# Perceiver block on one core: the queries' high products tile by tile, and the first four key jobs context part by context part

## The diff under test

The first of the three query passes (high weights x high rows) is cut by row tiles and placed between the transposes, each piece waiting for its own tile and its own part of the weights; nine of the ten filler matmuls there go. The first four key jobs, which used the ring one after the other, each over all three context parts, now run side by side in the four banks, context part by context part, and each part waits only for its own low half. VectorE's order becomes: query lows 0 and 1, low half of the value weights, key lows 0 and 1, query low 2, key low 2, query low 3, key low 3. The transfers of the queries wait for a semaphore of their own (`q_lo_ok`).

```diff
--- before.py
+++ after.py
@@ -188,6 +188,7 @@
         w_hi_ok, w_lo_ok = sem("w_hi_ok"), sem("w_lo_ok")
         setup_ok = sem("setup_ok")
         ctx_lo_first = sem("ctx_lo_first")
+        q_lo_ok = sem("q_lo_ok")
         half_ok, bias_ok = sem("half_ok"), sem("bias_ok")
         ln_step = sem("ln_step")
         rstd_ok = sem("rstd_ok")
@@ -1001,7 +1002,7 @@
                 else:
                     sp.wait_ge(ctx_lo_first, 1)
                 sp.dma_start(raw[:, k, :], ctxt[1, :, k, :]).then_inc(raw_in[k], 16)
-            sp.wait_ge(ring_free, TT + KD)
+            sp.wait_ge(q_lo_ok, KD)
             stack_queries(sp, 0)
             stack_keys(sp, -1, 5, TT + KD + 4)
             stack_keys(sp, -1, 7, TT + KD + 15)
@@ -1152,26 +1153,48 @@
             for _ in range(14):
                 nc.tensor.matmul(scores[:, 0, :], first_ones[:, 0:P], first_ones, start=True, stop=True)
             pe.wait_ge(cst_in, 16)
-            for t in range(TT):
+
+            def first_turned(t):
                 pe.wait_ge(xn_ok, t + 1)
                 for k in range(KD):
                     mm = nc.tensor.transpose(ring[:, t, k * P:(k + 1) * P], xn[:, t, k * P:(k + 1) * P], ident)
                 mm.then_inc(ring_full, 1)
-                for _ in range(3 if t < TT - 1 else 1):
-                    nc.tensor.matmul(scores[:, 0, :], first_ones[:, 0:P], first_ones, start=True, stop=True)
-
-            def q_products(k, c, part):
+
+            def q_products(k, c, part, tiles=(0, TT)):
 
                 a, b = P3[part]
-                return nc.tensor.matmul(scores[:, c, :], w_mem[:, a, k, c * P:(c + 1) * P], (zt_hi, zt_lo)[b][:, k, :],
-                                        start=k == part == 0, stop=k == KD - 1 and part == 2)
-
+                s = slice(tiles[0] * P, tiles[1] * P)
+                return nc.tensor.matmul(scores[:, c, s], w_mem[:, a, k, c * P:(c + 1) * P], (zt_hi, zt_lo)[b][:, k, s],
+                                        start=k == part == tiles[0] == 0, stop=k == KD - 1 and part == 2)
+
+            def high_products(k, t0, t1):
+                for c in range(KD):
+                    q_products(k, c, 0, (t0, t1))
+
+            first_turned(0)
+            nc.tensor.matmul(scores[:, 0, :], first_ones[:, 0:P], first_ones, start=True, stop=True)
+            first_turned(1)
+            pe.wait_ge(w_hi_ok, 1)
+            pe.wait_ge(hi_ok, 1)
+            high_products(0, 0, 1)
+            first_turned(2)
+            pe.wait_ge(hi_ok, 2)
+            high_products(0, 1, 2)
+            pe.wait_ge(w_hi_ok, 2)
+            high_products(1, 0, 1)
+            first_turned(3)
+            high_products(1, 1, 2)
+            pe.wait_ge(hi_ok, 3)
+            high_products(0, 2, 3)
+            high_products(1, 2, 3)
+            pe.wait_ge(w_hi_ok, 3)
+            high_products(2, 0, 3)
             pe.wait_ge(hi_ok, TT)
-            for k in range(KD):
-                pe.wait_ge(w_hi_ok, k + 1)
-                for c in range(KD):
-                    q_products(k, c, 0)
-            pe.wait_ge(ring_free, TT)
+            for k in range(KD - 1):
+                high_products(k, TT - 1, TT)
+            pe.wait_ge(w_hi_ok, KD)
+            high_products(KD - 1, 0, TT)
+            pe.wait_ge(ring_free, 2 * TT)
             for c in range(KD):
                 for k in range(KD):
                     q_products(k, c, 1)
@@ -1182,10 +1205,21 @@
                     mm = q_products(k, c, 2)
                 mm.then_inc(ring_full, 1)
                 n += 1
-            pe.wait_ge(ctx_lo_first, 1)
-            pe.wait_ge(ctx_lo_ok, KC - 1)
             pe.wait_ge(w_lo_ok, KD + 1)
-            for g in range(4, 8):
+            for k in range(KC):
+                if k:
+                    pe.wait_ge(ctx_lo_ok, k)
+                else:
+                    pe.wait_ge(ctx_lo_first, 1)
+                for m, job in enumerate(FIRST[0]):
+                    _, c, part = job
+                    mm = split_mm(ring[:, m, 0:CH], [(wkv_hi[:, 0, k, c * P:(c + 1) * P], wkv_lo[:, 0, k, c * P:(c + 1) * P])],
+                                  [(ctx_hi[:, 0, k, part * CH:(part + 1) * CH], ctx_lo[:, 0, k, part * CH:(part + 1) * CH])],
+                                  first=k == 0, last=k == KC - 1)
+                    if k == KC - 1:
+                        mm.then_inc(ring_full, 1)
+            n += len(FIRST[0])
+            for g in range(5, 8):
                 if g == 7:
                     pair_scores(pe, 0, 0)
                 for m, job in enumerate(FIRST[g - 4]):
@@ -1503,7 +1537,7 @@
                     norm_rows(dve, t - 1, t - 1)
             for t in range(TT):
                 dve.wait_ge(hi_ok, t + 1)
-                zt_low(t, ring[:, t, :]).then_inc(ring_free, 1)
+                zt_low(t, ring[:, t, :]).then_inc(ring_free, 2)
             dve.wait_ge(small_in, 16 * 4)
             nc.vector.tensor_scalar(bvs[:], bvr[:], WS, None, ALU.mult)
             nc.vector.tensor_scalar(bqk[:], braw[:, 0:2, :], WS, None, ALU.mult).then_inc(bias_ok, 1)
@@ -1515,15 +1549,23 @@
                 nc.vector.tensor_tensor(ctx_lo[:, 0, k, :], raw[:, k, :], ctx_hi[:, 0, k, :],
                                         ALU.subtract).then_inc(ctx_lo_ok if k else ctx_lo_first, 1)
             dve.wait_ge(bias_ok, 1)
-            n = TT
-            for c in range(KD):
-                if c == 2:
-                    first_low(dve, wv_raw, (wkv_hi[:, 1], wkv_lo[:, 1]), KD + 1)
+
+            def query_low(c):
+                dve.wait_ge(hi_ok, TT + c + 1)
+                nc.vector.scalar_tensor_tensor(q_all[:, 1, c, :], scores[:, c, :], bqk[:, 0, c:c + 1],
+                                               q_all[:, 0, c, :], ALU.add, ALU.subtract).then_inc(q_lo_ok, 1)
+
+            n = TT + KD
+            query_low(0)
+            query_low(1)
+            first_low(dve, wv_raw, (wkv_hi[:, 1], wkv_lo[:, 1]), KD + 1)
+            for m, job in enumerate(FIRST[0]):
+                if m >= 2:
+                    query_low(m)
                 dve.wait_ge(hi_ok, n + 1)
-                nc.vector.scalar_tensor_tensor(q_all[:, 1, c, :], scores[:, c, :], bqk[:, 0, c:c + 1],
-                                               q_all[:, 0, c, :], ALU.add, ALU.subtract).then_inc(ring_free, 1)
+                lo_job(job, n % RING).then_inc(ring_free, 1)
                 n += 1
-            for g in range(4, 8):
+            for g in range(5, 8):
                 if g == 7:
                     tile_maxima(dve, 1)
                     pair_max(dve, 1)
```

## What the kernel has to compute

```python
x = x + xattn(layernorm(x), ctx_768, Wq, bq, Wk, bk, Wv, bv, Wo, bo)   # x: (8, 64, 512), ctx_768: (8, 1601, 384)
# xattn:
q = x @ Wq.T + bq                     # 512 -> 512, 16 heads of 32
k = context @ Wk.T + bk               # 384 -> 512
v = context @ Wv.T + bv
attn = softmax(einsum("bihd,bjhd->bhij", q, k) * SCALE)
out = einsum("bhij,bjhd->bihd", attn, v).reshape(B, NQ, 512) @ Wo.T + bo
# behind it: x = x + linear_attention(layernorm(x)); x = x + experts(layernorm(x)), 8 experts, top 2
```

## Where the time went without the edit

| | before |
|---|---|
| time, median of 3 runs (lowest to highest) | 718.84 us (718.70 to 719.03) |
| time of the profiled execution | 719.14 us |
| its span | 716.9 us |
| TensorE matmuls busy | 701.6 us (98%) |
| VectorE busy | 554.2 us (77%) |
| ScalarE busy | 478.2 us (67%) |
| GpSimd busy | 311.6 us (43%) |

### Its profile

How to read it: one execution, slowest core, us unless ns; L and a number is a source line. 1 busy time by engine, 2 the same in 40 slices (tenths; PEclk the granted TensorE clock), 3 DMA queues, 4 the chain that set the end, 5 groups by cost and what they waited for, 6 DMA issues and landing times.

```text
span 716.9 us, 18045 instructions
## 1 busy us (share of the span) xinstructions
PE 701.6 (98%) x7503; PEld 530.2 (74%) x7503; DVE 554.2 (77%) x904; ACT 478.2 (67%) x731; POOL 311.6 (43%) x117
## 2 busy tenths in 40 slices
PE   8999999999999999999999999999998999999998
PEld 3687888888888888888888888887876656654443
DVE  7767877878787887878787877889888888875552
ACT  5548778877887788788788878988857743111120
POOL 2007635755754575368337645744323426200000
PEclk9999999999999999999999999999999999999999
DMA  8533474345337344733543473356442103103301
GB/s 321 180 72 93 88 227 100 96 121 168 71 82 227 87 97 90 224 71 76 166 127 81 89 231 92 77 145 181 129 129 70 65 16 118 60 4 114 118 0 59
DMA packets 41183, 81.78 MB, mean 114 GB/s; under 512 B 21616, under 2 KB 21744, under 8 KB 39440
## 3 DMA queue, kind: packets, MB, share of 16 engines
q1 hardware_dynamic: 41104, 80.66, 40.8%
HBM read 38.38 MB, written 1.05 MB: 55 GB/s over the span
## 4 chain that ended last, share of the span: by engine, by line
PE 86%; DVE 7%; DMA 2%; ACT 2%; issue 1%; SPq 1%; POOL 0%; POOLq 0%
PE banks L331 69%; PE banks L1116 6%; PE banks L1145 6%; DMA ctx_raw<-in_ctxt 1%; DVE tile_mx L1431 1%; PE banks L1124 1%; DVE probs L1443 1%; PE banks L1129 1%; PE banks L547 1%; PE banks L467 1%; PE banks L530 1%; DVE kv_mem L1424 1%; ACT probs L1305 0%; SPq L365 0%; DVE q_all L710 0%
## 5 line engine op out<-in xcount | busy, mean ns | idle before, releaser
L1053 POOL TENSOR_TENSOR pp<-probs,pp 124x1664 f16<-124x1664 f32 x63 | 210.9, 3348 | 268.0 <-ACT pp L1301 268.0
L331 PE MATMUL banks<-wkv_hi,ctx_hi 128*124 128x256 f16 (+1 forms) x624 | 171.8, 275 | 0.0
L331 PE MATMUL banks<-wkv_hi,ctx_lo 128*124 128x256 f16 (+1 forms) x624 | 170.1, 273 | 0.0
L331 PE MATMUL banks<-wkv_lo,ctx_hi 128*124 128x256 f16 (+1 forms) x624 | 170.1, 273 | 0.0
L1431 DVE TENSOR_REDUCE tile_mx<-banks 124x128 f32<-124x1664 f32 x64 | 121.0, 1890 | 45.7 <-PE banks L1116 45.7
L331 PE MATMUL banks<-ctx_hi,wkv_hi 128*128 128x403 f16 x384 | 128.6, 335 | 1.0 <-DVE q_all L1523 1.0
L331 PE MATMUL banks<-ctx_hi,wkv_lo 128*128 128x403 f16 x384 | 128.4, 334 | 0.0
L331 PE MATMUL banks<-ctx_lo,wkv_hi 128*128 128x403 f16 x384 | 128.3, 334 | 0.0
L1443 DVE TENSOR_TENSOR probs<-banks,mx_row 124x1664 f32<-124x1664 f32 x63 | 118.3, 1878 | 2.2 <-ACT mx_row L1292 1.6
L1305 ACT ACTIVATE probs<-probs 124x1664 f32<-124x1664 f32 x63 | 100.2, 1591 | 18.8 <-DVE probs L1443 18.6
L1301 ACT CAST pp<-probs 124x1664 f16<-124x1664 f32 x63 | 99.4, 1577 | 0.0
(11 more groups left out here) (179 smaller groups left out, 1043.1 us busy)
## 6 DMA issues: line engine op xcount, KB each, us to landing
ctx_raw<-in_ctxt SPq DMA_DIRECT2D x24, 806.0 KB, 6.6
kv_mem<-kst SPq DMA_DIRECT2D x192, 100.8 KB, 2.2
kv_mem<-zt_hi SPq DMA_DIRECT2D x128, 100.8 KB, 2.2
ctx_raw<-in_we SPq DMA_DIRECT2D x8, 1024.0 KB, 4.9
kv_mem<-zt_lo SPq DMA_DIRECT2D x64, 100.8 KB, 2.2
q<-q_all SPq DMA_DIRECT2D x96, 16.0 KB, 1.9
xs<-in_x SPq DMA_DIRECT2D x4, 256.0 KB, 4.3
kv_mem<-in_wq SPq DMA_DIRECT2D x4, 256.0 KB, 6.0
```

The costliest lines, as they stand in the source:

```text
L331: mm = nc.tensor.matmul(dst, (lh, ll)[a], (rh, rl)[b], start=first and i == 0, stop=last and i == n - 1)
L1053: nc.gpsimd.tensor_tensor(p_lo, pair_of(n), p_hi, ALU.subtract).then_inc(p_lo_ok, 1)
```

## Expected

TensorE, busy 98% of the span, was taken as the bound, so only time taken from its path in the head before the first scores counts: 2.8 us gained, 2.5 given back to the later queue, 718.5 us, range 716.9 to 720.0.

## On the chip

About level: a run takes 0.44% more time than it did.

| | before | after |
|---|---|---|
| time, median | 718.84 us (718.70 to 719.76, 8 runs) | 721.61 us (721.28 to 725.20, 8 runs) |
| ratio to before | | 1.0044, 95% interval 1.0035 to 1.0053 |
| time of the profiled execution | 719.14 us | 721.50 us |
| its span | 716.9 us | 719.6 us |
| TensorE's granted clock, mean over the span (1.000 is full speed) | 1.000 | 0.998 (0.995 in the runs of 725.20 and 724.45) |

What follows compares the result with a forecast made beforehand.

Steps and rivals of the forecast that it cites:

- TensorE gets ahead: Head: high pass ends 1.8 us earlier, 0.99 us key-job wait goes; TensorE about 2.8 us ahead, at scores by 40.0.
- The queue gives it back: Restacking transfers before first scores: queue starts 2.0 us later, TensorE waits some 2.5 us, scores start near 42.5.
- the assumed 25.4 us: VectorE, head: time from which the last context part of the key jobs, needed by the key lows, is done.
- the landing of the sixth key transfer: Queue before first scores: issued at 38.25, landed 2.2 us later at 40.45 before the change; now near 42.45.
- The clock: TensorE's clock might fall in the head or after the wait; named only within the 720.5 us case.
- strongest way to the other side: Head or after wait: TensorE's clock falls, or key jobs end 1.5 us late, passed on in full: 720.5 us; slower 0.17.

## Review

### Why the prediction was wrong

The prediction was 718.5 us, no change to speak of; the kernel takes 721.61 us against 718.84, 0.44% slower, outside the range given (716.9 to 720.0).

**The main cause.** The scores of the first pair wait for restacking transfers, and those wait for the low halves of all four queries. The change makes the third query low behind two key lows and the fourth behind three, so the queue starts at 29.73 us instead of 27.21 and the scores at 44.05 instead of 42.76, though TensorE is ready at 40.5. TensorE stands idle for 3.51 us and then gets half its clock (granted 0.50) for 3.4 us. With VectorE's order put back alone, and all the rest of the change kept, the kernel took 718.55 us (ratio to the kernel before 0.9990); with the wait filled by matmuls that nothing needs, it took 720.26 us (1.0016) at a granted clock of 0.999 to 1.000, where the changed kernel has 1.0044. The loss at the first transpose of maxima is 1.29 us of late landing and 1.46 us of clock, 2.75 in all, and the medians differ by 2.77.

**TensorE gets ahead: right, a little smaller.** The forecast had TensorE some 2.8 us ahead and at the scores by 40.0 us. Its wait began at 40.5, 2.2 us ahead. ScalarE's first cast of the head came 0.3 us later in that execution (8.57 against 8.27 us), and the high pass ended at 14.3, not 13.8. That the lead is real, and worth its 2.3 us when the transfers are there, is shown by the kernel with all four query lows ahead of the key lows and of the value weights' low half: scores at 40.47 us, 717.46 us, ratio 0.9972.

**The queue gives it back: right in kind, 1.55 us too small.** The forecast put the queue's start 2.0 us later, at 29.2, and the start of the scores near 42.5. The queue started at 29.73, and the scores at 44.05. Of the difference 0.53 us is the start (the first key sum, and with it the key lows, came 0.6 us later than the assumed 25.4 us), and 1.07 us is a query transfer whose issue took 1.67 us instead of 0.60. Single issues 0.6 to 1.3 us longer occur in all traces here. In the trace before the change it was that of the seventh key transfer, for which the first scores do not wait, and there was slack between landing and need besides: the forecast put the landing of the sixth key transfer at 40.45 us, by the median of 2.2 us from issue, but that transfer took 2.9 us and landed at 41.1, 1.6 us ahead of the scores at 42.76. The forecast used the slack up and priced what was left as if issues were all of one length.

**The clock: named, and left out of the sum.** A falling clock was the forecast's strongest way to the other side, with 720.5 us. But the forecast itself had TensorE waiting 2.5 us, and its sum still took full speed behind it, a term of nothing for which it gave no reason. The wait came out at 3.51 us, the clock fell, and that cost 1.46 us. Adding the two misses to the forecast, 718.5 + 1.55 + 1.46, gives 721.5 us; the kernel takes 721.61. The page "TensorE: Matmul & The Clock Gate" of the Trainium skill, section "HAM oscillation — how this bites in real kernels", describes a matmul loop in which each wait for a DMA lets the array fall to half clock, so that the next piece starts slow. This case's trace agrees: a 3.51 us wait for a DMA, then matmuls of 0.42 us where they take 0.27.

**No gain from the first half alone.** With the tile-wise high products alone TensorE ended the queries early and then waited 3.19 us for the first query low; the kernel took 720.69 us, slower than before (ratio 1.0019). The runs whose granted clock was 0.997 or 0.998 took the most (median 721.13 us, against 719.73 in the others), though the two groups touch (720.64 and 720.73). The key jobs side by side were not run without the tile-wise products.

**What stays open.** Why single transfers take up to 1.3 us longer to issue was not tried, so 1.07 us of the late start is seen and not explained. Nor is it settled why two of the changed kernel's eight runs took 724.45 and 725.20 us; their mean granted clock is 0.995, which, with half clock as the lower level, would be about twice as long a slow stretch as the 0.998 of the others (an estimate), but no trace of such a run was taken.

### What to carry to other kernels

When an engine is made to run ahead, follow every input of its next stage back to the last producer: here an in-order queue of 18 transfers, started by the last of four small VectorE instructions, set the start, and their place in VectorE's order decided between 2.8 us lost and 1.9 us won (ratio 0.9972). Put the operations that start a long transfer chain first on their engine, above all where the engine would otherwise stand idle. A lead that ends in a wait on TensorE like those of 3.2 and 3.5 us here may not be neutral: price the slow clock behind it as well. And look at what the moved instructions hold back in turn: with the query lows ahead of the key lows only, TensorE waited 1.42 us for the first key low in the trace taken.

### What the runs showed of the hardware

- TensorE's granted clock after a wait: full behind idle waits of 0.99 us and 1.42 us; at 0.50 for 3.4 us behind the one of 3.51 us. With the tile-wise products alone it went both ways: 1.00 in five runs, the traced one with its wait of 3.19 us among them, and 0.997 or 0.998 in the other five, about 1.4 us slower by the medians; the wait of those five was not traced.
- Putting 15 matmuls of 512 columns into the wait kept the granted clock at 0.999 or 1.000 in all ten runs.
- The issue of a restacking transfer on SyncE's queue takes 0.60 us, but single ones took 1.20 us (in the kernel before), 1.29, 1.34, 1.67, 1.85 and 1.87 us, one such in each of the six traces between the first query transfer and the first scores.
- The arrival of the same context data differs by 1.6 us between traces (third context cast at 19.17 and at 20.79 us).
